# Fewer zero products, X loaded ahead of the weights, the encoders' bias as one bf16 product, and another order in a two-layer decoder

### What is the reference?

```python
x = x + L0_attn(layernorm(x))      # 16 heads, window of 32, rotary, RMS norm of q and k
x = x + L0_xattn(layernorm(x), ctx)
x = x + L0_ffn(layernorm(x))       # 128 -> 512 -> 128, gelu
x = x + L1_attn(layernorm(x))      # linear attention with a causal mask, rotary, gate
x = x + L1_xattn(layernorm(x), ctx, mask)
# L1_ffn on layernorm(x), tokens in blocks of 128:
base = x @ W_base + b_base
h = relu(einsum('btd,ndh->nbth', x, W_enc) + b_enc[:, None, None, :])   # 8 experts x 32
recon = einsum('nbth,nhd->nbtd', h, W_dec) + b_dec
top1 = argmin(mean((recon - x) ** 2, over t and d), over experts)
adp = connected_idx[top1]
x = x + base + relu(x @ W_down[adp] + b_down[adp]) @ W_up[adp] + b_up[adp]
```

### What does the change do?

The fourteen leading zero products become nine (`WARM_START` 10 to 5, four more behind the arrival of X), and the sixteen later ones nine, at partly other places. X of half 1 is issued ahead of the first weights. `b_enc` is loaded to all 128 partitions; GpSimd splits it into three bf16 terms that sum to the fp32 value, puts term n on partition n and zeros elsewhere, and the bias enters a bank as one bf16 product of 128 x 128 ones with it. The lists of calls of all four compute engines are reordered.

```diff
-WARM_START = 10
+WARM_START = 5
 ...
-        b_enc = sb("b_enc", [1, NE * EH])
+        b_enc = sb("b_enc", [P, NE * EH])
+        bias_part = sb("bias_part", [P, 3, NE * EH], BF16)
+        bias_rest = sb("bias_rest", [P, NE * EH])
+        bias_row = sb("bias_row", [P, 3, NE * EH], BF16)
+        bias_split = sb("bias_split", [P, NE * EH], BF16)
 ...
             load_x(0)
+            load_x(1)
             load_a(0, heads, pack_in["a"])
-            load_x(1)
             load_a(heads, tables, heads_in)
             load_a(tables, width, tables_in)
 ...
-            sp.dma_start(b_enc[:, :], d["b_enc"]).then_inc(small_in, 16)
+            sp.dma_start(b_enc[:, :], d["b_enc"].partition_broadcast(P)).then_inc(small_in, 16)
 ...
+            def split_bias():
+                pool.wait_ge(small_in, SMALL)
+                pool.tensor_copy(bias_part[:, 0, :], b_enc[:, :]).then_inc(split_step, 1)
+                pool.wait_ge(split_step, 1)
+                pool.tensor_tensor(bias_rest[:, :], b_enc[:, :], bias_part[:, 0, :], ALU.subtract).then_inc(split_step, 1)
 ...
+                for n in range(3):
+                    pool.affine_select(bias_row[:, n, :], bias_part[:, n, :], [[0, NE * EH]], ALU.is_equal, 0.0, base=-n,
+                                       channel_multiplier=1).then_inc(split_step, 1)
 ...
+            split_bias()
             linear_value_room(0)
             linear_value_room(1)
 ...
             ln_root(0, LN_ATT0)
-            copy_xnT(0, LN_ATT0)
             ln_log(1, LN_ATT0)
             ln_root(1, LN_ATT0)
+            copy_xnT(0, LN_ATT0)
+            copy_xnT(1, LN_ATT0)
             square_heads(0)
-            copy_xnT(1, LN_ATT0)
+            square_heads(1)
 ...
-                pe.matmul(bank[b][1 + 2 * c][:, 0:NE * EH], ones[0:1, :], b_enc[0:1, :],
+                pe.wait_ge(split_step, 9)
+                pe.matmul(bank[b][1 + 2 * c][:, 0:NE * EH], ones_b[:, :], bias_split[:, :],
                           start=True, stop=False, skip_group_check=True)
 ...
             start_warm()
             transpose_xn(0, LN_ATT0, 0)
             transpose_xn(0, LN_ATT0, 1)
+            transpose_xn(1, LN_ATT0, 0)
+            transpose_xn(1, LN_ATT0, 1)
             project_heads(0, LN_ATT0, 0)
-            transpose_xn(1, LN_ATT0, 0)
+            project_heads(1, LN_ATT0, 0)
             project_heads(0, LN_ATT0, 1)
+            mean_squares(0)
+            project_heads(1, LN_ATT0, 1)
+            mean_squares(1)
 ...
+            keep_warm(bank[0][3], 1)
 ...
-            keep_warm(bank[1][0], 2)
             maxima_scores(0, 0, 1, 0)
 ...
-            keep_warm(bank[1][3], 1)
 ...
+            keep_warm(bank[1][1], 1)
             maxima_scores(1, 0, 0, 0)
 ...
-            keep_warm(bank[0][0], 1)
-            cross_scores_left(0, 0)
 ...
-            keep_warm(bank[1][1], 2)
+            keep_warm(bank[1][1], 1)
             linear_products(1, 0)
 ...
-            encoder_bias(0, 0)
-            encoder_bias(0, 1)
+            encoder_bias(0, 1)
+            encoder_bias(0, 0)
+            encoder_bias(1, 0)
             encoders(0, 0)
             encoders(0, 1)
             transpose_xn(1, LN_F1, 0)
             transpose_xn(1, LN_F1, 1)
             gram(0, 0)
             encoder_bias(1, 1)
-            encoder_bias(1, 0)
             encoders(1, 0)
```

More of the change, by code:

```diff
@@ L382, in sum_states @@
                     pool.tensor_tensor(state[b][:, n, :], state[b][:, n, :], before, ALU.add).then_inc(state_sum[b], 1)
+            def split_bias():
[3 more added lines that the diff above has]
+                pool.tensor_tensor(bias_rest[:, :], b_enc[:, :], bias_part[:, 0, :], ALU.subtract).then_inc(split_step, 1)
+                pool.wait_ge(split_step, 2)
+                pool.tensor_copy(bias_part[:, 1, :], bias_rest[:, :]).then_inc(split_step, 1)
+                pool.wait_ge(split_step, 3)
+                pool.tensor_tensor(bias_part[:, 2, :], bias_rest[:, :], bias_part[:, 1, :], ALU.subtract
+                                   ).then_inc(split_step, 1)
+                pool.wait_ge(split_step, 4)
+                for n in range(3):
+                    pool.affine_select(bias_row[:, n, :], bias_part[:, n, :], [[0, NE * EH]], ALU.is_equal, 0.0, base=-n,
+                                       channel_multiplier=1).then_inc(split_step, 1)
+                pool.wait_ge(split_step, 6)
+                pool.tensor_tensor(bias_split[:, :], bias_row[:, 0, :], bias_row[:, 1, :], ALU.add).then_inc(split_step, 1)
+                pool.wait_ge(split_step, 8)
+                pool.tensor_tensor(bias_split[:, :], bias_split[:, :], bias_row[:, 2, :], ALU.add).then_inc(split_step, 1)
             def weigh_own(b, parts, tokens, done):
@@ L410, in _ @@
             zero_operand()
+            make_identity()
+            ones_column(0)
+            shift_room(1)
+            window_value_room(0)
             pad_rows()
-            ones_column(0)
-            window_value_room(0)
-            make_identity()
             window_value_room(1)
-            shift_room(1)
+            epsilons()
+            ones_column(1)
             short_ones()
             shift_room(0)
-            epsilons()
-            ones_column(1)
+            split_bias()
             linear_value_room(0)
@@ L423, in _ @@
             spread_values(0)
+            spread_values(1)
             sum_states(0)
             sum_states(1)
-            spread_values(1)
             own_of_x(0)
+            own_of_x(1)
             own_of_xT(0)
-            own_of_x(1)
             own_of_xT(1)
@@ L614, in _ @@
             window_probs(0, 3)
+            copy_outputs(0)
             window_exp(1, 0)
-            copy_outputs(0)
+            window_exp(1, 1)
             window_probs(1, 0)
-            window_exp(1, 1)
+            copy_oT(0)
             window_exp(1, 2)
+            window_probs(1, 1)
             window_exp(1, 3)
[L621 to L624, removed]
             ln_log(0, LN_X0)
             ln_root(0, LN_X0)
+            window_probs(1, 2)
+            window_probs(1, 3)
+            copy_xnT(0, LN_X0)
+            cross_query(0, 0)
             copy_outputs(1)
-            copy_xnT(0, LN_X0)
             copy_oT(1)
-            cross_query(0, 0)
             ln_log(1, LN_X0)
@@ L639, in _ @@
             cross_probs_left(0, 0)
+            sums_log(0, 0)
+            sums_inverse(0, 0)
             cross_probs(1, 0, 0)
@@ L680, in _ @@
             split_queries(0, 1)
+            tanh_gate(0)
             split_queries(0, 2)
+            copy_keys(1)
             split_queries(0, 3)
-            tanh_gate(0)
-            copy_keys(1)
             split_queries(1, 0)
             split_queries(1, 1)
-            tanh_gate(1)
             split_queries(1, 2)
             split_queries(1, 3)
+            tanh_gate(1)
             log_exp_tables()
@@ L692, in _ @@
             ln_root(0, LN_GATE)
+            affine_oT(0)
             ln_log(1, LN_GATE)
             ln_root(1, LN_GATE)
-            affine_oT(0)
-            affine_oT(1)
             ln_log(0, LN_X1)
             ln_root(0, LN_X1)
+            affine_oT(1)
+            copy_xnT(0, LN_X1)
+            cross_query(0, 1)
             ln_log(1, LN_X1)
             ln_root(1, LN_X1)
-            copy_xnT(0, LN_X1)
             copy_xnT(1, LN_X1)
-            cross_query(0, 1)
             cross_query(1, 1)
@@ L725, in _ @@
             encode(0, 0)
+            copy_xnT(1, LN_F1)
             square_x(1)
-            copy_xnT(1, LN_F1)
             encode(0, 1)
+            square_x(0)
             encode(1, 0)
@@ L1078, in _ @@
             norm_moments(1, LN_ATT0)
+            normalise(0, LN_ATT0, 0)
+            normalise(0, LN_ATT0, 1)
             normalise(1, LN_ATT0, 0)
             normalise(1, LN_ATT0, 1)
-            window_room(0)
             rotate_sin(0)
@@ L1089, in _ @@
             normal_queries(0, 2)
+            normal_keys(0)
             normal_queries(0, 3)
-            normal_keys(0)
+            window_room(0)
             rotate_sin(1)
             rotate_cos(1)
+            window_room(1)
             rotate_sum(1)
@@ L1100, in _ @@
             window_maxima(0, 3)
+            cross_setup_bias()
             cross_setup_keys(0)
-            cross_setup_bias()
+            normal_queries(1, 1)
+            cross_setup_values(0)
+            normal_queries(1, 2)
             normal_keys(1)
-            cross_setup_values(0)
-            normal_queries(1, 1)
-            normal_queries(1, 2)
             normal_queries(1, 3)
+            cross_setup_less()
             window_maxima(1, 0)
             window_maxima(1, 1)
+            copy_outputs(0)
             window_maxima(1, 2)
-            copy_outputs(0)
-            window_maxima(1, 3)
             window_outputs(0, 0)
             window_outputs(0, 1)
-            route_table()
+            window_maxima(1, 3)
             norm_stats(0, LN_X0, 0)
@@ L1118, in _ @@
```

(127 more changed lines are left out.)

93 lines of the change are left out of this document (36 added, 57 removed).

### What does the profiler show before the change?

The page is one execution under the profiler, slowest core; times in us unless marked ns, Lnnn a source line. Parts: engine busy times, 40 slices in busy tenths (PEclk is TensorE's granted clock), DMA queues, the critical chain, the costliest instruction groups (busy, mean ns, idle before and its releaser), DMA issues.

```text
span 131.0 us, 3565 instructions; the slowest of 8 cores (129.8 to 131.0 us)
## 1 busy us (share of the span) xinstructions
PE 120.4 (92%) x1458; PEld 82.3 (63%) x1458; DVE 76.9 (59%) x226; ACT 65.7 (50%) x146; POOL 15.4 (12%) x47
## 2 busy tenths in 40 slices
PE   5989999999798999999999998798799899999983
PEld 2356687868554645668798675674444555676862
DVE  0616999396949640433648979457749800557170
ACT  3134526577442347498778797013450287454230
POOL 7000000202000000000000366000000000236200
PEclk9999999999999999999999999999999999999998
DMA  3998296000000000000000000000000000000000
GB/s 96 169 263 278 70 397 250 18 0 5 0 3 0 5 0 5 0 0 0 0 5 0 0 0 5 0 8 5 0 0 0 5 0 5 0 0 0 0 5 20
DMA packets 2609, 5.30 MB, mean 40 GB/s; under 512 B 657, under 2 KB 1698, under 8 KB 2466
## 3 DMA queue, kind: packets, MB, share of 16 engines
q1 hardware_dynamic: 2594, 5.07, 12.5%
HBM read 5.01 MB, written 0.07 MB: 39 GB/s over the span
## 4 chain that ended last, share of the span: by engine, by line
PE 75%; DVE 13%; ACT 6%; issue 4%; POOL 0%; DVEq 0%; ACTq 0%; POOLq 0%
PE banks L1280 9%; PE banks L1262 6%; DVE shift L912 5%; PE banks L1556 4%; PE banks L1546 4%; PE banks L1274 4%; PE banks L1492 3%; PE banks L1381 3%; PE banks L1396 3%; PE banks L1303 3%; PE banks L1513 3%; PE banks L1705 2%; PE banks L1306 2%; PE banks L1650 2%; PE banks L1574 2%
## 5 line engine op out<-in xcount | busy, mean ns | idle before, releaser
L912 DVE TENSOR_REDUCE shift<-banks 128x8 f32<-128x616 f32 x16 | 12.0, 793 | 2.7 <-PE banks L1492 2.7
L1262 PE MATMUL banks<-zeros 128*128 128x512 bf16 x30 | 11.4, 498 | 1.4 <-POOL zeros L331 1.4
L450 ACT ACTIVATE lnv<-mv,eps 128x2 f32<-128x2 f32 x14 | 4.1, 295 | 16.1 <-DVE mv L764 16.1
L759 DVE BATCH_NORM_STATS2 stats<-banks 128x6 f32<-128x128 f32 x24 | 6.3, 296 | 9.8 <-PE banks L1306 7.3
L465 ACT ACTIVATE xnT_row<-banks 128x256 f32<-128x256 f32 x10 | 3.8, 384 | 11.0 <-PE banks L1274 10.9
L1492 PE MATMUL banks<-k_heads,qx 32*128 32x308 f32 x64 | 8.8, 441 | 0.5 <-DVE shift L912 0.5
L924 DVE TENSOR_TENSOR oT<-banks,den_rT 128x256 f32<-128x256 f32 x4 | 1.7, 425 | 12.7 <-ACT den_rT L532 11.2
L768 DVE TENSOR_SCALAR xn<-banks,mv,rstd 128x128 f32<-128x128 f32 x20 | 7.3, 402 | 2.7 <-ACT rstd L455 2.7
L517 ACT ACTIVATE probs<-banks,mask_col 128x512 f32<-128x512 f32 x8 | 5.0, 688 | 6.6 <-PE banks L1513 6.5
L1274 PE MATMUL banks<-ident_sb,xn 128*128 128x128 f32 x24 | 6.5, 307 | 1.5 <-DVE xn L768 1.5
L1546 PE MATMUL banks<-probs,vx 128*32 128x256 f32 (+1 forms) x96 | 7.7, 382 | 0.0
(11 more groups left out here) (215 smaller groups left out, 274.4 us busy)
## 6 DMA issues: line engine op xcount, KB each, us to landing
pack_e<-in_pack_e SPq DMA_DIRECT2D x1, 1038.5 KB, 15.1
pack_b<-in_pack_b SPq DMA_DIRECT2D x1, 835.5 KB, 9.1
pack_a<-in_pack_a SPq DMA_DIRECT2D x1, 709.5 KB, 7.2
pack_c<-in_pack_c SPq DMA_DIRECT2D x1, 514.0 KB, 10.5
pack_d<-in_pack_d SPq DMA_DIRECT2D x1, 481.0 KB, 13.4
pack_m<-in_pack_m SPq DMA_DIRECT2D x1, 320.0 KB, 7.2
X<-in_x SPq DMA_DIRECT2D x2, 128.0 KB, 3.1
rows<-in_rows SPq DMA_DIRECT2D x1, 256.0 KB, 9.8
```

The costliest lines, as they stand in the source:

```text
L759: dve.bn_stats(stats[b][:, c, :], norm_source(b, ln)[:, c, :]).then_inc(stats_done[b], 1)
L912: dve.tensor_reduce(shift[b][:, c, 2 * i:2 * i + 2, 0:GH], banks[b][:, 2 * i:2 * i + 2, 0:GK].rearrange("p g (h k) -> p g h k", k=S2), AX. ...
L1262: pe.matmul(target[:, :], zeros[:, 0:P], zeros[:, :], start=True, stop=True)
```

### How fast was the old version?

| | |
|---|---|
| median of 3 runs | 133.43 us (132.9 to 133.65) |
| the profiled execution's own time | 133.19 us |
| its span on the slowest core | 131.0 us (cores 129.8 to 131.0) |
| TensorE busy | 120.4 us (92%) |
| VectorE busy | 76.9 us (59%) |
| ScalarE busy | 65.7 us (50%) |
| GpSimd busy | 15.4 us (12%) |
| chain that ended last | PE 75%, DVE 13%, ACT 6%, issue 4% |

### What was expected?

TensorE, busy 92% of the span, was taken to set the pace, with other bounds in three stretches. The sum was 133.4 - 1.2 (start) - 0.9 (encoders) - 0.7 (middle) = 130.6 us, range 128.8 to 132.4.

### Did it help?

The edit cost 0.73% of the run time.

The ratio of the changed kernel to the kernel before is 1.0073, with a 95% interval of 1.0038 to 1.0107: 0.7% slower, where 2% faster was forecast. It rests on six executions of 133.44 to 135.32 us, against a median of 133.42 us before. The median over all 23 executions of the changed kernel is 142.84 us, since in 13 of them (in 1 of 23 of the kernel before) some cores showed a granted TensorE clock of 0.80 to 0.83 and took 141 to 145 us; those, and four that were disturbed less, are left out of the ratio.

A forecast was written before the change was run, and what follows sets the result against it.

The forecast's parts named there:

- a gain of 1.2 us: Start: at most 1.4 us between the tables' landing and the old rotation's beginning, of which 1.2 us was counted.
- the transposes begin 2.2 us earlier: Start: with nine zero products the last ends near 5.3 us, so the transposes can begin 2.2 us earlier.
- the slack before the cos and sin tables land: Start: matmuls between 5.3 and 7.5 us probably run at half rate, absorbed by the wait for tables near 9.9 us.
- The bound by the tables: Start: VectorE's rotation needs the cos and sin tables, landing near 9.9 us, which limits the gain to 1.4 us.
- The other side: Start: TensorE stays at 1.2 GHz until about 12 us, giving 134.8 us; slower by over 0.5% had chance 0.07.
- Splitting the bias is GpSimd work in its long idle time and costs nothing: Middle: GpSimd's split of the bias was priced at no time at all.
- The encoders' term: Encoders: bf16 bias products replace fp32 pairs; only the late pair is fully exposed, so 0.9 us of 1.7 is gained.
- The term for fewer products and new order in the middle: Middle: seven fewer zero products are 1.5 us of work, mostly in TensorE's waits; with the new order 0.7 us gained.

### Why was the prediction wrong?

**The main cause of the measured outcome is the new start:** nine zero products, X of half 1 ahead of the first weights, and the reordered calls up to the first window scores. In place of a gain of 1.2 us it lost 1.0 us: VectorE's first rotation, the product of the projected heads with the sin table, began at 11.8 us in the median core, against 10.8 us before. With the start of before put back and the rest of the change kept, the ratio to the kernel before was 0.9968 (0.9931 to 1.0006) instead of 1.0073; with the new start alone put into the kernel before, its one execution with a clock above 0.9 in all cores took 134.74 us against 132.9.

**The step that failed first is that the transposes begin 2.2 us earlier, with the half rate behind them hidden by the slack before the cos and sin tables land.** I took 5.25 us for the first normalised X from the old kernel. The change loads X of half 1 next and lets VectorE take the statistics of half 1 before it normalises half 0. In the slowest core X of half 1 landed at 5.1 us, and the transposes began at 6.25 us, 0.58 us after the ninth zero product and only 1.1 us earlier than before. TensorE stayed at 1.2 GHz until past 10 us: twelve projection instructions took 4.11 us, and 2.83 us in a core at 2.4 GHz. That is more than the slack: the tables landed at 10.5 us, and the rotation waited for the projections until 11.75 us. In the two cores in which both halves landed by 3.6 us there was no gap, the rotation began at 10.1 to 10.2 us, waiting for the tables as I had said, and the spans were 128.1 and 128.2 us.

**How far the gap is shown as the cause.** Of the 40 cores of all profiled executions with nine zero products, in whichever kernel, 25 waited 0.38 us or more before their transposes and 14 of these ran the projections at 1.2 GHz; of the 15 that didn't wait so long, one did. With fourteen zero products none of 40 cores did. So fewer zero products and a late X together leave a core cold, with its projections at 1.2 GHz, but not every time, and what decides it core by core isn't shown. Fewer zero products alone, in the kernel before, left no core cold and cost 0.36%; with the changed loads and VectorE's new order added, four of eight cores were cold. That the start as a whole costs the time is shown from both sides; how the loss divides among its parts isn't.

**The bound by the tables was right, and the 1.2 us were still too large.** I took 11.3 us for the old rotation from the slowest core. In the median core it began at 10.8 us, so that even warm cores, at 10.1 to 10.2 us, gained about 0.6 us. And an earlier rotation needn't shorten the kernel: with nine zero products alone in the kernel before it began 0.7 us earlier in the median core, and the median span fell by 0.1 us.

**The other side was named and judged too rare.** I had written that TensorE might stay at 1.2 GHz until about 12 us, at 134.8 us in all, within a 7% chance of slower. It happened, until 9.7 to 11.0 us, in six of eight cores, and 133.4 to 135.3 us was measured. That 134.8 lies near is in part luck: I let 4 us of matmuls double, and the cold projections took 1.3 us longer. The slowest of eight cores counts, so what happens in some cores happens to the time.

**"Splitting the bias is GpSimd work in its long idle time and costs nothing" was wrong.** It is idle time of GpSimd, not of what it shares with VectorE. In the slowest core the product that makes the keys took 0.89 us instead of 0.42, TensorE stood still for 1.28 us near 25 us, and its granted clock was half from about 27 to past 30 us; that the gap brought the half clock is read from their order in time. From the first rotation to the last output product this core took 106.8 us, a core without the dip 104.6. With the split moved to a quiet stretch the products took 0.42 to 0.48 us, and the four profiled cores of that run that didn't fall to 0.83 had no dip near 28 us. Beside the old start this move lowered the median core from 129.75 to 129.4 us but not the kernel's time (ratios 0.9968 and 0.9981 to the kernel before, intervals overlapping), so it's a part of the single core's loss and not shown as a part of the whole's.

**The encoders' term came out near, a little too small.** I forecast 0.9 us, as one pair of bias products was hidden. From the last output product to the end the median core took 13.43 us, before 14.55, a gain of 1.1 us. No run put the fp32 bias back alone, so what the bf16 products gave and what the new order of the calls in this stage gave isn't separated.

**The term for fewer products and new order in the middle was too large.** I forecast 0.7 us; cores without a dip, a short stretch at half clock, took 104.5 to 105.3 us from the first rotation to the last output product, before 104.5 to 105.5 us, medians 0.4 us apart. And it brought something unpriced: with the old start and the rest of the change 47 of 80 cores had a clock below 0.994, with the split moved as well 29 of 80, with the kernel before 4 of 152. So the split seems to be behind some of these dips and something else in the rest of the change behind others. Which gap draws each wasn't traced beyond a few cores.

The two cores of the changed kernel that were neither cold nor had a dip thus do show most of the forecast: 128.1 and 128.2 us against a median of 130.4 before. They are two of eight in one execution. The forecast was made for such a core, and the time is that of another.

### What carries over to other kernels?

Price products that only keep TensorE awake against the latest arrival of the operand over all cores, and against what the same change does to that arrival. Then run the longer and the shorter row of them on all cores: here fourteen of them removed the cold start, and with the new order behind them the clock fell to 0.81 in most cores instead. Read every core of a profile, not the one that it shows: on eight cores a gap that opens in some of them sets the time. Work moved to an idle GpSimd isn't free by that alone: beside it a VectorE product of two operands in SBUF took 0.89 us instead of 0.42, so look at what VectorE runs there and whether TensorE waits for it.

### What did the runs show of the hardware?

The granted clock of a core can fall to 0.81, in the 20 profiled cores that fell between 10.7 and 13.7 us, and stay there to the end, which costs a core 11 to 13 us. In the changed kernel it befell 44 of 184 cores, with the split moved as well 16 of 32, with fourteen zero products 34 of 40, with both 36 of 40; with the old start none of 160, and with the new start alone in the kernel before 14 of 32. The kernel before fell in 1 of 23 executions. It always took both cores of a pair (0 and 1, 2 and 3, 4 and 5, 6 and 7), 75 times over all recorded executions, never one alone: in one execution 0 and 1, 4 and 5, 6 and 7 fell, while 2 and 3 kept 1.000 and 0.995. In these runs the cold start and this fall excluded each other: of the 40 profiled cores with both halves' projections back to back, the 29 that ran the projections at 2.4 GHz include 20 that fell, and none of the 11 cold ones did. What all the kernels with many such falls share is TensorE's run of projections with nothing small between them; but the kernel with only the loads, nine zero products and VectorE's order changed had it in 2 of 4 executions too. What draws it is therefore open.

The Trainium skill, "TensorE: Matmul & The Clock Gate", section "Seeing it yourself", tells of a peak-current limiter that takes a die to 13/16 of the clock within about 5 to 20 us of a third core's start on dense matmuls. The 0.81 from near 12 us on agrees with the size and the time; that cores 2 and 3 kept the full clock while 0 and 1 of the same die fell does not agree with the whole die, and the measurement decides.

A half clock also came in short pieces, each about 3.4 us long: behind TensorE's gap at 24 to 26 us in the changed kernel's cores 2 and 4, and in core 3 from 7.6 to 11.0 us, behind a gap of 1.62 us. It came without such a gap too: with nine zero products in the kernel before, one core was at half clock from 18.0 to 21.4 us, and its longest wait on TensorE from 12 us on was 0.43 us.
